# Weighted values and probability sums kept transposed in four column tiles

## What was changed

`va` (17 columns a head) becomes `vz`, in which the values of a head lie with zeros beside them, so that a stationary of 32 columns holds two head slots, one for each group G, of which one is zero. `oz` holds ones in place of the values in the same way. The moving operand is now `pT`, all 170 query tokens, and the output of heads g and 4 + g goes to partitions 32g to 32g + 31 of the bank: first 170 columns of weighted values, then 170 columns of row sums, each repeated over 16 partitions. Both groups G accumulate into the same place. The division writes `oT` directly; the transposes of `o` and the copy go away. The weights `wv`, `wo` and the bias `bv` are reordered on the host to the new order of heads. The four quarter calls of `values` become two, each where the first of its quarters was: the quarter after the scores and the quarter after the key spreads are gone from there.

```diff
@@ -132,13 +132,13 @@
     kop = sb("kop", [KP, 2, 4, 2 * TP], F32R)
     ksq = sb("ksq", [KP, 2, TP])
     kbrow = sb("kbrow", [1, 2, KP])
-    va = sb("va", [HT, 2, 2, HEADS, DH + 1])
+    vz = sb("vz", [HT, 2, 2, 4, 4, DH])
+    oz = sb("oz", [HT, 2, 2, DH])
     mx = sb("smax", [HT, 2, HEADS])
     mhi = sb("mhi", [HT, 2, HEADS], F32R)
     mp = sb("mp", [HT, 2, KP])
     pT = sb("pT", [HT, 2, 4, 2, TP])
-    oinv = sb("oinv", [HT, 2, HEADS])
-    o = sb("o", [HT, 2, E])
+    rz = sb("rz", [KP, TP])
     oT = sb("oT", [KP, TP])
     sT = sb("sT", [KP, TP])
     h2 = sb("h2", [HT, UN, 2, E])
...
@@ -276,13 +275,16 @@
 
     @block.gpsimd
     def _(pool):
-        fills = ((gx[:, :, :, TOK:TP], 0.0), (yT[:, :, TOK:TP], 0.0), (mp[:, :, 0:MAX_ROW], 0.0), (mp[:, :, MAX_ROW:KP], 1.0), (va[:, :, :, :, DH:DH + 1], 1.0),
+        fills = ((gx[:, :, :, TOK:TP], 0.0), (yT[:, :, TOK:TP], 0.0), (mp[:, :, 0:MAX_ROW], 0.0), (mp[:, :, MAX_ROW:KP], 1.0), (vz[:], 0.0), (oz[:], 0.0),
                  (mhalf[:], -0.5), (mv[:], 1.0), (ones[:], 1.0 / E), (npix[:], 1.0 / NPIX),
                  (spread[:].bitcast(F32), 0.0))
         assert len(fills) == FILLS
         for t, v in fills:
             nc.gpsimd.memset(t, v).then_inc(s_fill, 1)
         pool.wait_ge(s_fill, FILLS)
+        for G in range(2):
+            ins = nc.gpsimd.memset(oz[:, G, G, :], 1.0)
+        ins.then_inc(s_one, 1)
         pool.wait_ge(s_ct, 16)
 
         def gamma(i, q, r):
...
@@ -409,14 +412,16 @@
                 pe.wait_ge(s_qc, 2 * p + n + 1)
                 to_operand(n, s_rk, 2, khi, klo)
 
-            def values(G, t):
-
-                for h in range(4 * G, 4 * G + 4):
-                    for k in range(2):
-                        n = HT - k
-                        at = (t * HEADS + h) * (DH + 1)
-                        ins = mm(b5[0:HT, at:at + DH + 1], pT[0:n, G, h % 4, k, half(t)], va[0:n, i_par(r, 1), k, h, :],
-                                 start=(k == 0), stop=(k == 1))
+            def values(G):
+
+                for k in range(2):
+                    n = HT - k
+                    for at, sums in ((0, False), (TP, True)):
+                        for g in range(4):
+                            lhs = oz[0:n, G] if sums else vz[0:n, i_par(r, 1), k, g, 2 * G:2 * G + 2]
+                            ins = mm(b5[32 * g:32 * g + 32, at:at + TP], lhs.rearrange("p a c -> p (a c)"), pT[0:n, G, g, k, :],
+                                     start=(G == 0 and k == 0 and not sums), stop=(G == 1 and k == 1),
+                                     skip_group_check=True)
                 return ins
 
             if att:
...
@@ -429,18 +434,12 @@
                 for t in range(2):
                     ins = mm(b5[0:HT, t * E:t * E + E], xT[:, i_par(r, 2), half(t)], wv[:], start=True, stop=True)
                 ins.then_inc(s_v, 1)
-            if last:
-                pe.wait_ge(s_on, i + 1)
-                w(pe, s_xT, min(c, NI) if isinstance(i, int) else c)
-                for t in range(2):
-                    ins = nc.tensor.transpose(b7[:, half(t)], o[:, t, :], ident[0:HT, 0:HT])
-                ins.then_inc(s_ot, 1)
             if tok:
                 convolution(i_par(r, 4), (4,)).then_inc(s_cv, 1)
             if score:
                 scores(0)
             if last:
-                pe.wait_ge(s_oT, i + 1)
+                pe.wait_ge(s_on, i + 1)
                 mm(b6[:, 0:TP], wo[:], oT[:], start=True, stop=True).then_inc(s_wo, 1)
             if proj:
                 pe.wait_ge(s_xT, p + 1)
...
@@ -460,7 +459,7 @@
             if tok:
 
                 pe.wait_ge(s_y, c + 1)
-                w(pe, *((s_oT, i + 1) if last else (s_xT, c)))
+                w(pe, s_xT, c)
                 for t in range(2):
                     ins = nc.tensor.transpose(b7[0:HT, t * E:t * E + E], yT[:, i_ring(r, 4), half(t)], ident[:])
                 ins.then_inc(s_ht, 1)
...
@@ -496,12 +496,10 @@
                     pe.wait_ge(s_ql, p + 1)
                 elif score:
                     pe.wait_ge(s_ve, b + 1)
-                values(0, 0)
+                values(0).then_inc(s_pv, 1)
             if score:
                 scores(2)
                 scores(3)
-            if att:
-                values(0, 1).then_inc(s_pv, 1)
             if more:
                 pe.wait_ge(s_gx, c + 2)
 
...
@@ -514,7 +512,7 @@
                 spread_q(1)
             if att:
                 pe.wait_ge(s_e, 4 * a + 4)
-                values(1, 0)
+                values(1).then_inc(s_pv, 1)
             if tok:
                 pe.wait_ge(s_x, c + 1)
                 w(pe, s_h2, i + 1 if last else 0)
...
@@ -531,9 +529,6 @@
             if proj:
                 spread_k(0)
                 spread_k(1)
-            if att:
-                values(1, 1).then_inc(s_pv, 1)
-
         pipeline(pe, body)
 
     @block.scalar
...
@@ -561,9 +556,6 @@
 
             if att:
                 exponentials(0)
-            if last:
-                act.wait_ge(s_ot, i + 1)
-                activation(oT[:], b7[:, 0:TP], ACT.Copy).then_inc(s_oT, 1)
             if att:
                 exponentials(1)
             if proj:
...
@@ -705,8 +697,8 @@
             if score:
                 dve.wait_ge(s_v, b + 1)
                 w(dve, s_pv, 2 * (b - 1))
-                V.tensor_copy(va[:, i_par(r, 2), :, :, 0:DH],
-                              b5[0:HT, 0:2 * E].rearrange("p (t h d) -> p t h d", t=2, d=DH)).then_inc(s_ve, 1)
+                V.tensor_copy(vz[:, i_par(r, 2)].rearrange("p t g c d -> p (t g) c d")[:, :, 0:4:3, :],
+                              b5[0:HT, 0:2 * E].rearrange("p (n G d) -> p n G d", G=2, d=DH)).then_inc(s_ve, 1)
             if tok:
                 dve.wait_ge(s_nm, q + 2)
                 V.scalar_tensor_tensor(tb[:], gmean[:], inmr[:, r:r + 1], gbias[:], ALU.mult, ALU.add).then_inc(s_tb, 1)
...
@@ -781,12 +773,10 @@
             if att:
 
                 dve.wait_ge(s_pv, 2 * a + 2)
-                ov = b5[0:HT, 0:2 * HEADS * (DH + 1)].rearrange("p (t h d) -> p t h d", t=2, d=DH + 1)
-                V.reciprocal(oinv[:], ov[:, :, :, DH]).then_inc(s_oi, 1)
-                dve.wait_ge(s_oi, a + 1)
-                w(dve, s_ot, a)
-                V.tensor_tensor(o[:].rearrange("p t (h d) -> p t h d", d=DH), ov[:, :, :, 0:DH],
-                                oinv[:].unsqueeze(3).to_broadcast([HT, 2, HEADS, DH]), ALU.mult).then_inc(s_on, 1)
+                V.reciprocal(rz[:], b5[:, TP:2 * TP]).then_inc(s_rz, 1)
+                dve.wait_ge(s_rz, a + 1)
+                w(dve, s_wo, a)
+                V.tensor_tensor(oT[:], b5[:, 0:TP], rz[:], ALU.mult).then_inc(s_on, 1)
             if devs:
                 dve.wait_ge(s_is, q + 3)
                 V.scalar_tensor_tensor(inmr[:], stat[:, :, 0], -1.0, istd[:], ALU.mult, ALU.mult).then_inc(s_nm, 1)
...
@@ -1494,6 +1484,10 @@
     def column(v):
         return v.reshape(-1, 1)
 
+    def by_tile(v):
+
+        return v.reshape(v.shape[:-1] + (2, 4, DH)).swapaxes(-3, -2).reshape(v.shape)
+
     edge = np.full(ZG, 2.0)
     edge[[0, -1]] = 1.0
     row = np.arange(KP) % 32
...
@@ -1504,12 +1498,12 @@
             selm[p, p - row[p] + 28] = 1.0
     small = {
         "columns": np.concatenate([
-            column(f["L0_tok_b"]), column(f["L0_attn_ln_g"]), column(f["L0_attn_ln_b"]), column(f["L0_attn_bv"]),
+            column(f["L0_tok_b"]), column(f["L0_attn_ln_g"]), column(f["L0_attn_ln_b"]), column(by_tile(f["L0_attn_bv"])),
             column(f["L0_attn_bo"]), heads(f["L0_attn_bq"], f["L0_attn_bqp"]).T,
             heads(f["L0_attn_bk"], f["L0_attn_bkp"]).T, np.repeat(f["L0_attn_pscale"].reshape(2, 4).T, 32, 0),
             np.zeros((KP, 1), np.float32)], 1),
         "wq": heads(f["L0_attn_wq"], f["L0_attn_wqp"]), "wk": heads(f["L0_attn_wk"], f["L0_attn_wkp"]),
-        "wv": f["L0_attn_wv"], "wo": f["L0_attn_wo"], "wr": f["L0_ffn_Wr"], "ident": np.eye(KP), "selm": selm, "cst": cst,
+        "wv": by_tile(f["L0_attn_wv"]), "wo": by_tile(f["L0_attn_wo"].T).T, "wr": f["L0_ffn_Wr"], "ident": np.eye(KP), "selm": selm, "cst": cst,
         "qcst": np.broadcast_to(np.concatenate([cst[:32, 0], cst[:32, 1]])[None], (KP, 64)),
         "ps8": np.broadcast_to(f["L0_attn_pscale"][None], (KP, HEADS)),
         "zwt": np.broadcast_to((1.0 + np.outer(edge, edge)).reshape(1, ZT), (KP, ZT)),
```

More of the change, by code:

```diff
@@ L41 @@
 SETUP = 8
-FILLS = 10
+FILLS = 11
 MAX_ROW = 96
@@ L157, in tower_tokens @@
     s_fill = sem("s_filled")
+    s_one = sem("s_ones_columns")
     s_zs = sem("s_zs")
@@ L197, in tower_tokens @@
     s_pv = sem("s_pv")
[L198 to L201, removed]
+    s_rz = sem("s_row_sums_inverted")
+    s_on = sem("s_oT")
     s_wo = sem("s_wo")
@@ L319, in _ @@
         pe.wait_ge(s_fill, FILLS)
+        pe.wait_ge(s_one, 1)
         for c, t in enumerate((wq[:, 0, :], wq[:, 1, :], wk[:, 0, :], wk[:, 1, :], wv[:])):
@@ L474, in body @@
                 w(pe, s_y, c + 1 if tok else 0)
```

(1 more changed line is left out.)

## The computation

```python
attn = softmax(logits, axis=-1)                      # b h i j, 169 x 169 for each of 8 heads
out_s = einsum('bhij,bhjd->bhid', attn, v_s)         # d = 16
out = out_s.transpose(0, 2, 1, 3).reshape(b, l, c) @ wo + bo
h = layernorm(h + out)
```

## The kernel as it stood

| | |
|---|---|
| median of three runs | 1447.99 us |
| span of the profiled execution | 1445.5 us |
| PE busy in the span | 1202.2 us (83%) |
| DVE busy | 956.2 us (66%) |
| ACT busy | 610.6 us (42%) |
| POOL busy | 431.0 us (30%) |
| PE busy in 350 to 650 us | 300.00 of 300 us, granted clock 0.98 |
| DVE busy in 350 to 650 us | 229.73 of 300 us |

### Profiler output for the unedited kernel

How to read it: one execution, slowest core, us unless ns; L and a number is a source line. 1 busy time by engine, 2 the same in 40 slices (tenths; PEclk the granted TensorE clock), 3 DMA queues, 4 the chain that set the end, 5 groups by cost and what they waited for, 6 DMA issues and landing times. The chain is left out here.

```text
span 1445.5 us, 31766 instructions
## 1 busy us (share of the span) xinstructions
PE 1202.2 (83%) x10805; PEld 1150.5 (80%) x10805; DVE 956.2 (66%) x3126; ACT 610.6 (42%) x1217; POOL 431.0 (30%) x563
## 2 busy tenths in 40 slices
PE   5999999999999999999999999999801158777700
PEld 4999999999999999999999999999701146565500
DVE  4677777787777777777787777677447744432325
ACT  0554554554555554554555554455200023223207
POOL 3322122122213212122222213210000037777755
PEclk8999999999999999999999999999655579889955
DMA  4000000000000000000100100000070003333345
GB/s 135 1 7 27 8 26 6 27 26 8 26 5 26 21 12 27 6 26 5 28 26 5 28 5 8 7 7 7 9 239 19 0 23 68 53 54 51 50 110 220
DMA packets 55302, 52.16 MB, mean 36 GB/s; under 512 B 18783, under 2 KB 50464, under 8 KB 55000
## 3 DMA queue, kind: packets, MB, share of 16 engines
q1 hardware_dynamic: 43992, 43.17, 9.9%
q0 software_dynamic: 11264, 8.40, 4.4%
HBM read 35.58 MB, written 21.50 MB: 39 GB/s over the span
## 5 line engine op out<-in xcount | busy, mean ns | idle before, releaser
L418 PEld LDWEIGHTS bank<-va,pT 85*85 85x85 f32 (+1 forms) x4096 | 346.2, 157 | 0.4
L418 PE MATMUL bank<-va,pT 85*85 85x17 f32 (+1 forms) x4096 | 342.1, 226 | 0.0
L308 POOL TENSOR_TENSOR rs<-ve,mhalf 85x4 f32<-85x4 f32 x68 | 68.2, 1003 | 791.1 <-DVE ve L677 791.1
L698 DVE TENSOR_REDUCE smax<-ring 85x4 f32<-85x676 f32 x256 | 207.5, 850 | 36.5 <-PE ring L380 36.4
L554 ACT ACTIVATE pT<-ring 85x680 f32<-85x680 f32 x256 | 187.2, 732 | 84.9 <-PE ring L365 83.1
L560 ACT ACTIVATE qop<-ring 128x680 fp32r<-128x680 f32 x128 | 88.8, 736 | 237.5 <-PE ring L389 237.3
L779 DVE CAST qop<-bank 32x1360 fp32r<-32x1360 f32 x64 | 101.1, 1580 | 93.6 <-PE bank L529 93.6
L396 PE MATMUL bank<-gx,tokpack 128*128 128x170 f32 x640 | 142.8, 342 | 1.7 <-ACT stat L586 1.7
L380 PE MATMUL ring<-kop,qop 128*85 128x170 f32 x1024 | 131.5, 261 | 0.1
L365 PE MATMUL ring<-qop,kop 128*85 128x170 f32 x1024 | 128.1, 258 | 0.8 <-DVE qop L779 0.4
L298 POOL TENSOR_TENSOR gx<-xz,tokpack 128x169 f32<-128x169 f32 x256 | 124.5, 516 | 0.0
(11 more groups left out here) (208 smaller groups left out, 2270.3 us busy)
## 6 DMA issues: line engine op xcount, KB each, us to landing
xz<-in_xz SPq DMA_DIRECT2D x64, 182.5 KB, 2.7
acc_rows<-h_rows SPq DMA_DIRECT2D x1, 5408.0 KB, 21.0
fin<-acc_rows SPq DMA_DIRECT2D x7, 768.0 KB, 5.8
out_tokens<-fout SPq DMA_DIRECT2D x7, 768.0 KB, 3.4
w<-in_W SPq DMA_DIRECT2D x16, 256.0 KB, 3.2
h_rows<-h SPq DMA_DIRECT2D x64, 42.5 KB
h_rows<-h SPq DMA_DIRECT2D x64, 42.0 KB
tokpack<-in_tokpack SPq DMA_DIRECT2D x1, 1165.0 KB, 6.9
```

The lines of the kernel that those rows point to most:

```text
L418: ins = mm(b5[0:HT, at:at + DH + 1], pT[0:n, G, h % 4, k, half(t)], va[0:n, i_par(r, 1), k, h, :], start=(k == 0), stop=(k == 1))
L698: V.tensor_reduce(mx[:, t, 4 * G:4 * G + 4].rearrange("p (u g) -> p u g", u=2), ring[n % 2][0:HT, :, 0:2 * TP].rearrange("p u (g c) -> p u ...
```

## A guess before measuring

TensorE was taken to set the pace in the token phase. Per image 0.0 - 0.15 (removed transposes) + 0.5 (new wait) + 0.1 = +0.45 us, over 64 images +29 us, gave 1477 us, range 1345 to 1545.

## On the chip

The edit saved 4.5% of the run time.

The changed kernel takes 1383.44 us (median of four runs, 1383.23 to 1383.88) against 1448.36 us of the kernel before, measured beside it (1446.6 to 1448.91). The ratio is 0.9554, 95% interval 0.954 to 0.9567: 65 us less, 4.5%.

A forecast was written before the change was run, and what follows sets the result against it.

The forecast's parts named there:

- the other outcome: Values on TensorE: all four column groups stream together, kernel about 1345 us; chance of faster 0.37.
- 0.0 for the values: Token phase, TensorE: first term of the per-image sum, no net change in time for the weighted values.
- the 0.1 for entering and leaving the tiles: Token phase, TensorE: last term of the per-image sum, +0.1 us.
- the pairs that the prediction worried about: Values on TensorE: each f32 product is a pair of instructions for one column group, back to back.
- strongest way to the other side: Values on TensorE: four column groups together, 2.2 us, saving 2.4 us per image, about 1345 us; faster had chance 0.37.
- 0.8 us for new waits: In the case of four groups together: new waits give back about 0.8 us of the 2.4 us saved per image.
- The wait that the moved last quarter opens: Before the next scoresT: TensorE idles about 0.5 us per image, waiting for the DVE cast that patches qop.

## Review

### Why the prediction was wrong

The prediction said 1477 us, range 1345 to 1545, and slower; the kernel took 1383.44 us. The range held the time only because its lower end was the price of the other outcome, in which four tiles stream together. The direction was wrong.

**The main cause of the outcome is that four column tiles streamed at once.** The prediction's sum has 0.0 for the values, as if only two tiles overlapped, 32 x 0.14 = 4.5 us per image. That was the author's estimate, and it is the step that failed: no run shows the 0.0, nor the 0.1 for entering and leaving the tiles. The values of an image fell from 4.67 to 2.59 us, and entering and leaving took 0.4 us. Within a block eight instructions of 170 columns start every 0.29 us, 0.036 us each, a quarter of the 0.14 us that such an instruction takes in the convolution. With the same products issued tile by tile, eight instructions in a row for one, the values took 6.18 us and the kernel 1613.06 us, and the extra 3.59 us per image times 64 is the whole difference of 230 us. In the trace of that kernel the instructions do not all start in order either: one for the next tile starts at 603.45 us, ahead of three for the tile before, up to 603.88 us, that stand earlier in the stream. With four in a row for one tile the kernel took 1387.9 us: the pairs that the prediction worried about did next to no harm here. The prediction's strongest way to the other side named this mechanism, at 2.2 us per image and 1345 us, and gave it too small a chance; its 0.8 us for new waits was below the 1.1 us measured.

**The gain does not come from the new order of the calls.** Before, the values were computed in four quarters spread over TensorE's stream; now two halves stand where the first and third quarter were. With the column tiles put back to the four old places the kernel took 1387.79 us. With the old 17-column products moved to the two new places it took 1548.32 us. So the column tiles are worth about 60 us in the old order and 165 us in the new one, and the new order alone costs the old products 100 us.

**The wait that the moved last quarter opens was forecast rightly.** The last quarter had filled the time until VectorE had patched qop for the next scores. The prediction priced the wait at 0.5 us, and it measured 0.65 us. The old products in the new order took 0.85 us more per image. With the column tiles in the old order the wait was filled again and nothing was gained, because TensorE then waited longer for oT: the value projection came 1.08 us behind the convolution in place of 0.78. The prediction priced this wait as if nothing else stood behind it. Its cause is also broader than was said: ScalarE's copies of the key spreads ended so late, at 621.76 us, that the second of the next scores, at 621.83, could have started at most 0.07 us sooner without the patch (an estimate from these two times in the trace of the changed kernel).

**A second wait was missed.** The division now runs over 128x170. The reciprocal grew from 0.25 to 1.22 us on VectorE and stands between the qop patch and the value projection, which came 0.46 us later. With the reciprocal cut to 16 columns, so that the other columns were left undivided, the kernel took 1347.48 us, 36 us less. The prediction's sum had no term for it, though the trace of before had the operation at 16 columns.

**The clock was missed, and it is more than a quarter of the gain.** The prediction took no account of the mean granted clock of 0.98. Ahead of the long stretch at a clock of 0.50 with which the token phase ended in every kernel (129.7 to 150.2 us), that mean hid 12 falls to 0.50, each 3.4 us long with 1.6 us of lost time, 19 us in all; they are gone with the narrow products. TensorE's records were gapless when it fell: busy for 1.17 of 1.17 us ahead of the fall at 916.9 us, and for 3.20 of 3.20 us in it. What stood ahead was the same in all 12: two blocks of 16 instructions of 17 columns with eight instructions of scores between. With the old products in the new order, 32 of them in one run, the clock fell 50 times, each time at the end of such a run or within 1.0 us behind it. In the five kernels with 170-column values it did not fall between 40 us and the long stretch. What in TensorE's work sets off a fall is not settled here; that the narrow products go with the falls is.

**The sum of what was measured**, in us of the span of the profiled run: 59 images at a full pipeline, 14.62 in place of 15.28 each at full clock, 39; the 12 falls, 19; the last four images while the pipeline empties, 4.8; together 63 of 63.2. Within an image, 2.1 us saved in the values and 0.12 us behind the value projection, where the transposes of o were, pay for 1.1 us of new waits and 0.4 us of smaller losses.

**Entering and leaving the tiles took about 0.1 us each, four times per image.** From the last scores to the values it is 613.50 - 612.97 = 0.53 us where it was 571.03 - 570.60 = 0.43, and the last eight instructions of a block take 0.40 us where the others take 0.29. With two blocks that is 0.4 us per image; the prediction had 0.1 us in its sum. With the values in four blocks they took 2.85 us in place of 2.59.

### What to carry to other kernels

Here small f32 products with outputs of 32 rows went to four column tiles and ran four at a time. Order such products so that no tile gets a long run: here a block took 1.29 us with runs of two instructions and 1.32 us with runs of four, but 3.09 us with runs of eight. Before a matmul is turned round to have a longer moving side, price what reads its output: here the reciprocal over 170 columns in place of 16 took back 36 us of a gain that came out at 65 us. And look at the falls of the granted clock one by one: a mean of 0.98 hid 19 us, and a mere change of order made 50 falls out of 12.

### What the runs showed of the hardware that was not expected

- In the changed kernel eight f32 instructions of 170 columns, two for each of four 32-column tiles, start every 0.29 us (614.39 - 614.10), and so four in 0.14 us. The two for each tile are one f32 product: a row of four products at L422 counts x8. Issued tile by tile, two instructions start in 0.29 us where one tile works alone (603.44 - 603.15). A block of 32 such instructions takes 1.29 us when each tile gets runs of two (the changed kernel), 1.32 us with runs of four (two products in a row), and 3.09 us with runs of eight (one tile after the other).
- Instructions for different column tiles did not all start in the order of the stream: issued tile by tile, the next tile's first one started at 603.45 us, 0.14 to 0.43 us ahead of three that stand before it.
- The granted clock fell to 0.50 although TensorE had no gap (busy 1.17 of 1.17 us ahead of the fall at 916.9 us in the kernel before). With the pipeline running there were 12 short falls with 17-column matmuls in blocks of 16, 50 with blocks of 32, and none with 170-column ones, though TensorE had more idle time there (busy 284 of 300 us in the changed kernel against 300 in the kernel before).
- At a granted clock of 0.50 the 64 narrow instructions of the last image took 9.1 us in the kernel before, in place of 4.67, and those in column tiles 4.5 in the changed kernel, in place of 2.59.
- VectorE's f32 reciprocal from PSUM took 0.26 us for 128x16 (the short reciprocal) and 1.22 us for 128x170 (the changed kernel), 6.2 ns for each of the 154 columns between; the multiplication behind it took 0.33 us for 170.
